# Expert rows added to the output in memory inside the loop, inverse roots on ScalarE, and a regrouped TensorE turn

**Profile.** One profiled execution on the slowest core, in us unless ns is written; L12 is line 12 of the kernel. 1 busy time (PEld: TensorE's weight loads), 2 busy tenths in 40 slices (PEclk: granted clock), 3 DMA queues, 4 the chain that ended last, 5 costly groups with the idle time before them and its releaser, 6 DMA issues.

```text
span 1447.4 us, 42805 instructions
## 1 busy us (share of the span) xinstructions
PE 1303.7 (90%) x15407; PEld 1219.0 (84%) x15408; DVE 1092.0 (75%) x1950; ACT 1039.5 (72%) x3316; POOL 959.3 (66%) x925
## 2 busy tenths in 40 slices
PE   5757999999999999999999999999999999999900
PEld 5736999899998999898989999899989998999800
DVE  7696777877777777877777777777787777777688
ACT  4655777878787787877787788787777778777700
POOL 6306777777777777776777777777777777777500
PEclk8968999999999999999999999999999999999955
DMA  9601112110121112111120112111111112011099
GB/s 302 237 0 55 38 36 65 59 36 29 33 94 33 33 36 65 54 36 35 60 65 29 33 36 86 37 36 36 59 61 36 33 62 66 30 34 36 27 339 361
DMA packets 68557, 102.67 MB, mean 71 GB/s; under 512 B 7592, under 2 KB 50096, under 8 KB 68528
## 3 DMA queue, kind: packets, MB, share of 16 engines
q1 hardware_dynamic: 47536, 60.33, 12.5%
q0 software_dynamic: 12288, 33.57, 7.4%
q10 hardware_dynamic: 8704, 8.39, 1.7%
HBM read 68.71 MB, written 33.55 MB: 71 GB/s over the span
## 4 chain that ended last, share of the span: by engine, by line
PE 74%; DVE 8%; issue 7%; DMA 4%; ACT 3%; POOL 3%; SPq 1%; DVEq 0%; POOLq 0%; ACTq 0%
PE hidden_ps L1067 23%; PE ffn_ps L1119 18%; PE attn_ps L967 12%; PE scores_ps L1105 4%; PE scores_ps L1147 4%; PE scores_ps L1126 3%; DMA out_dram<-raw 3%; ACT scratch L565 3%; PE scores_ps L1059 2%; PE scores_ps L1134 2%; PE hidden_ps L1053 2%; DVE scratch L787 1%; PE ffn_ps L1010 1%; POOL xy L420 1%; PE hidden_ps L996 1%
## 5 line engine op out<-in xcount | busy, mean ns | idle before, releaser
L565 ACT ACTIVATE scratch<-scores_ps,nmax 128x64 f32<-128x64 f32 x1024 | 303.7, 350 | 75.4 <-DVE nmax L840 75.4
L400 POOL TENSOR_TENSOR rms<-rms,minus_half 128x32 f32<-128x32 f32 x64 | 349.4, 5459 | 5.3
L1067 PE MATMUL hidden_ps<-gTh,w1h 128*128 128x256 f32 x1024 | 309.8, 303 | 1.5 <-issue 1.5
L1119 PE MATMUL ffn_ps<-w2h,hh 128*128 128x256 f32 x1024 | 289.0, 282 | 0.0
L1067 PE MATMUL hidden_ps<-gTl,w1h 128*128 128x256 f32 x1024 | 287.1, 280 | 0.0
L1067 PE MATMUL hidden_ps<-gTh,w1l 128*128 128x256 f32 x1024 | 286.8, 280 | 0.0
L1119 PE MATMUL ffn_ps<-w2h,hl 128*128 128x256 f32 x1024 | 283.2, 277 | 0.0
L1119 PE MATMUL ffn_ps<-w2l,hh 128*128 128x256 f32 x1024 | 283.1, 277 | 0.0
L565 ACT ACTIVATION_READ_ACCUMULATOR scratch<-scores_ps,nmax 128x1 f32 x1024 | 250.2, 244 | 0.0
L1067 PEld LDWEIGHTS hidden_ps<-gTh,w1h 128*128 128x128 f32 x1024 | 193.6, 189 | 14.3 <-issue 14.3
L760 DVE TENSOR_TENSOR hl<-hf,hh 128x512 fp32r<-128x512 f32 x256 | 181.1, 707 | 17.7 <-ACT hh L542 17.7
(11 more groups left out here) (182 smaller groups left out, 2997.6 us busy)
## 6 DMA issues: line engine op xcount, KB each, us to landing
raw<-in_L_ffn_W_dram SPq DMA_DIRECT2D x32, 512.0 KB, 4.0
xn_all<-in_L_attn_x_dram SPq DMA_DIRECT2D x16, 512.0 KB, 8.8
normed_rows<-xn_all SPq DMA_DIRECT2D x16, 512.0 KB, 6.4
xres<-in_L_attn_x_dram SPq DMA_DIRECT2D x64, 128.0 KB, 2.0
side<-expert_rows SPq DMA_DIRECT2D x16, 512.0 KB, 5.6
out_dram<-raw ACTq DMA_DIRECT2D x32, 256.0 KB, 6.0
hf<-expert_rows SPq DMA_DIRECT2D x8, 512.0 KB, 5.7
xy<-expert_rows SPq DMA_DIRECT2D x8, 512.0 KB, 5.7
```

What stands on the lines that cost most here:

```text
L400: step(nc.gpsimd.tensor_tensor(rms[:, :], rms[:, :], minus_half[:, :].to_broadcast([P, 2 * H]), ALU.pow), base)
L565: ex = nc.scalar.activation(e_sb[:, jj * DC + ag % DC, ag // DC, :], S[:, jj, ag * P:ag * P + WIN], ACT.Exp, bias=nmax[:, u:u + 1], accum_ ...
L1067: return MM(HB[:, q % 2, (f % 2) * UNIT:(f % 2 + 1) * UNIT], (w1h, w1l, w1h)[k][:, c, f * P:(f + 1) * P], (gTh, gTh, gTl)[k][:, c, :], sta ...
L1119: last = MM(FM[:, n * D:(n + 1) * D], h[:, c, rows], w[:, c, :], start=(c == 0 and k == 0), stop=(c == FCH - 1 and k == 2))
```

**Starting point.**

| what | value |
| --- | --- |
| median of 3 runs | 1450.5 us (1447.18 to 1452.9) |
| profiled execution: its own time, its span | 1449.2 us, 1447.4 us |
| busy share of the span: TensorE, VectorE, ScalarE, GpSimd | 90%, 75%, 72%, 66% |
| memory traffic over the span | 68.71 MB read, 33.55 MB written |
| granted TensorE clock, 170 to 1350 us | 1.00 of full speed |
| TensorE's waits for the staged tile (line 1010 for line 391), 200 to 1350 us | 13.6 us in 8 waits |
| one turn in the middle, scores to scores (698.78 to 717.28 us) | 18.5 us |

**Reference program.**

```python
xn = _layernorm(x)
x = x + attention(xn) + experts(xn)

def attention(xn):
    q, k, v = split_heads(xn @ wq + bq, xn @ wk + bk, xn @ wv + bv)
    q, k = rmsnorm(q, qn_w), rmsnorm(k, kn_w)          # t * rsqrt(mean(t*t) + eps) * w
    scores = q @ k.T / sqrt(16), masked to a window of 64
    # a row-wise log-fitness is added here; the softmax takes it out again
    return softmax(scores) @ v @ wo + bo

def experts(xn):
    vals, idx = top_k(xn @ Wr.T, 2)
    w = softmax(vals)
    order = argsort(idx.reshape(-1)); rev = order // 2
    chunks = xn[rev].reshape(8, 2048, 256)
    eo = gelu(chunks @ W1) @ W2
    return zeros.at[rev].add(eo * w.reshape(-1)[order])
```

**Modification.** The buffer of expert rows in memory and the stage that reads it back are gone. The output is started as a copy of the input, memory to memory. In every turn the finished expert rows are weighted (the two weights of a token travel with its normed row as two more columns) and added to the output in memory by indirect transfers with an addition: each unit sends its rows that are a token's first and those that are its second in two separate additions, each waiting for the one before; rows of the other kind are sent with a factor of zero to a token not otherwise in that addition. The attention's result is added in the same way, eight tiles at a time, once per expert, and the last tile at the end.

The inverse root of the mean squares moves from a power on GpSimd to a logarithm and an exponential on ScalarE with one refining step on VectorE. TensorE's turn is regrouped, and the values' projection gets another PSUM bank.

```diff
@@ output and rows in memory @@
-    xn_rows = nc.dram_tensor("normed_rows", [N, D], F32).ap()
-    expert_out = nc.dram_tensor("expert_rows", [ROWS, D], F32).ap()
+    xn_rows = nc.dram_tensor("normed_rows", [N, ROW], F32).ap()
...
+            for k in range(INIT):
+                sp.dma_start(out_flat[k], x_flat[k]).then_inc(s["out_begun"], 16)
@@ gpsimd @@
-                step(nc.gpsimd.tensor_tensor(rms[:, :], rms[:, :], minus_half[:, :].to_broadcast([P, 2 * H]),
-                                             ALU.pow), base)
...
+            def add_attention(first_tile, tiles):
+                nc.gpsimd.dma_start(ot[:, bass.ds(first_tile, tiles), :], xn_all[:, bass.ds(first_tile, tiles), 0:D],
+                                    accum_op=ALU.add).then_inc(s["attn_added"], 16)
...
+                wait("first_free", i + 1)
+                wait("first_evicted", i + 1)
+                add_rows(0, "first_added")
+                wait("y_evicted", i + 2)
+                if ahead >= 1:
+                    factors(i + 1)
                 if ahead >= 2:
                     next_toks(i + 2)
...
                     wait("gT_ps", i + 2)
+                    wait("factor_ready", i + 2)
                     gather(i + 2)
...
+                wait("first_added", (i + 1) * (16 * US))
+                if ahead >= 1:
+                    next_places(i + 1, 0, "first_free")
+                wait("second_free", i + 1)
+                add_rows(1, "second_added")
...
+            wait("second_added", NT * (16 * US))
+            wait("acc_done", NT + 1)
+            add_attention(NT - 1, 1)
@@ scalar @@
+            def root_start(t):
+                act.wait_ge(s["ss_ready"], t + 1)
+                nc.scalar.activation(log_ms[:, :], ss[:, :], ACT.Ln, bias=eps[:, :], scale=1.0 / DH).then_inc(s["log_ready"], 1)
+                act.wait_ge(s["log_ready"], t + 1)
+                nc.scalar.activation(rms[:, :], log_ms[:, :], ACT.Exp, scale=-0.5).then_inc(s["root_begun"], 1)
...
-            for g in range(GROUPS):
-                act.wait_ge(s["combined"], g + 1)
-                nc.scalar.dma_start(ot[:, g * GT:(g + 1) * GT, :], ost[:, g % OUT]).then_inc(stored[g % OUT], 16)
@@ vector @@
+            def refine_root(t):
+                dve.wait_ge(s["half_ready"], t + 1)
+                dve.wait_ge(s["root_begun"], t + 1)
+                step(V.tensor_tensor(root_t[:, :], half_ms[:, :], rms[:, :], ALU.mult), cur[0])
+                step(V.tensor_tensor(root_t[:, :], root_t[:, :], rms[:, :], ALU.mult), cur[0])
+                V.scalar_tensor_tensor(rms[:, :], root_t[:, :], 1.5, rms[:, :], ALU.subtract, ALU.mult).then_inc(s["rms_ready"], 1)
...
-            def expert_evicted(u):
+            def expert_rows(u, which, name, done):
                 dve.wait_ge(s["y_ps"], u + 1)
-                dve.wait_ge(s["y_free"], u + 1)
-                V.tensor_copy(ysb[:, :, :].rearrange("p n d -> p (n d)"), FM[:, :]).then_inc(s["y_evicted"], 1)
+                dve.wait_ge(s["factor_ready"], u + 1)
+                dve.wait_ge(s[name], u + 1)
+                V.tensor_tensor(yab[:, which, :, :], FM[:, :].rearrange("p (n d) -> p n d", n=US),
+                                factor[:, which * US:(which + 1) * US].unsqueeze(2).to_broadcast([P, US, D]), ALU.mult).then_inc(s[done], 1)
@@ vector, the end @@
-            for g in range(GROUPS):
-                dve.wait_ge(gathered[g % OUT], (g // OUT + 1) * 16)
...
@@ tensor @@
             def project_v(t):
-                split_product(M[:, 0:D], lambda c: xTh[:, c, :], lambda c: xTl[:, c, :],
+                split_product(S[:, 2, 0:D], lambda c: xTh[:, c, :], lambda c: xTl[:, c, :],
...
             def turn(e, i, first, last_turn, ahead=2):
+                pe.wait_ge(s["v_ready"], i + 1)
                 scores(i, first)
-                pe.wait_ge(s["v_ready"], i + 1)
+                pe.wait_ge(s["acc_done"], i + 1)
                 if ahead >= 1:
                     project_qk(i + 1)
                     transpose_rows(i + 1)
                 expert_pair(i, e)
-                transpose_exp(i, 0)
...
                     hidden(i + 1, 0)
+                transpose_exp(i, 0)
                 transpose_exp(i, 1)
                 if ahead >= 1:
-                    hidden(i + 1, 1, 0, HIDDEN // 2)
+                    hidden(i + 1, 1)
+                    hidden(i + 1, 2)
                 transpose_sums(i)
-                if ahead >= 1:
-                    hidden(i + 1, 1, HIDDEN // 2, HIDDEN)
                 values_product(i)
-                if ahead >= 1:
-                    hidden(i + 1, 2)
                 if ahead >= 2:
                     pe.wait_ge(s["y_evicted"], i + 2)
                     transpose_x(i + 2)
                 if ahead >= 1:
                     pe.wait_ge(s["l_kept"], i + 1)
                     transpose_qk(i + 1)
+                    hidden(i + 1, 3)
+                    pe.wait_ge(s["at_ready"], i + 1)
+                    project_v(i + 1)
                 project_out(i)
-                if ahead >= 1:
-                    hidden(i + 1, 3, 0, HIDDEN * 3 // 4)
-                    pe.wait_ge(s["acc_done"], i + 2)
-                    project_v(i + 1)
-                    hidden(i + 1, 3, HIDDEN * 3 // 4, HIDDEN)
```

More of the change, by code:

```diff
@@ L44, in attention_and_experts @@
     UE = (ROWS // NE) // UNIT
-    assert TB == UE and B == NE and WIN * 2 == P
+    assert TB == UE and B == NE and WIN * 2 == P and UE > 2 and US == TOPK
+    ROW = D + TOPK
+    ROOT_AT = 6
     HP = 4
@@ L98, in attention_and_experts @@
         rms = sb("rms", [P, 2 * H])
+        log_ms = sb("log_ms", [P, 2 * H])
+        half_ms = sb("half_ms", [P, 2 * H])
+        root_t = sb("root_t", [P, 2 * H])
+        eps = sb("eps", [P, 1])
         qz = sb("qz", [P, DC, 2, 2, WIN])
@@ L114, in attention_and_experts @@
         lsum = sb("lsum", [P, NU])
[L115 to L118, removed]
+        xg = sb("xg", [P, US, ROW])
+        side = sb("side", [P, 2, 1024])
+        yab = side[:, 0, :].rearrange("p (w n d) -> p w n d", w=2, n=US)
         gTh, gTl = sb("gTh", [P, DC, UNIT], F32R), sb("gTl", [P, DC, UNIT], F32R)
@@ L145, in attention_and_experts @@
         row_i = at[:, 0:P].bitcast(I32)
-        best = xy[:, 1].rearrange("p n d -> p (n d)")
-        m0, m1, key_max, gap, gap_e, total = [best[:, k * NT:(k + 1) * NT] for k in range(6)]
+        best = hf[:, 0, :]
+        m0, m1, rank0, rank1, gap_e, w0, w1, swap = [best[:, k * NT:(k + 1) * NT] for k in range(8)]
         key = arr(4).rearrange("p (n e) -> p n e", e=NE)
@@ L167, in attention_and_experts @@
         chosen = arr(3)[:, 0:P]
+        in_order = arr(3)[:, P:2 * P]
+        tok_f, low_tok, high_tok, sec_f = [arr(k // 4)[:, k % 4 * P:(k % 4 + 1) * P] for k in range(4)]
+        z_row, z_ones, z_diag = arr(1)[:, 0:P], arr(1)[:, P:2 * P], arr(1)[:, 2 * P:2 * P + 2]
+        z_kept = arr(1)[:, 3 * P:3 * P + 2]
+        shift_a, shift_b = arr(2)[:, 0:P], arr(2)[:, P:2 * P]
         def half_words(k):
@@ L272, in _ @@
             load_piece(0, 1)
+            sp.wait_ge(s["xn_high"], NG)
+            sp.wait_ge(s["weighted"], 1)
+            for g in range(NG):
+                sp.dma_start(xn_t[:, g * G4:(g + 1) * G4, :], xn_all[:, g * G4:(g + 1) * G4, :]).then_inc(s["xn_written"], 16)
             for k in range(2, PIECES):
@@ L275, in _ @@
                 load_piece(0, k)
[L278 to L307, removed]
-            for g in range(GROUPS):
[L309 to L314, removed]
+            with sp.Fori(1, NE) as e:
+                sp.wait_ge(s["w_split"], e * PIECES)
+                for k in range(2):
+                    load_piece(e, k)
+                for k in range(2):
+                    sp.wait_ge(s["w_split"], e * PIECES + k + 1)
+                    load_piece(e, k + 2)
+            sp.wait_ge(s["out_begun"], 16 * INIT)
+            sp.wait_ge(s["first_added"], 16 * US * NT)
+            sp.wait_ge(s["second_added"], 16 * US * NT)
+            sp.wait_ge(s["attn_added"], 16 * (NE + 1))
         @block.gpsimd
@@ L427, in _, with factors, next_places, add_rows @@
             steps[0] = 0
+            def factors(u):
+                wait("xg_loaded", (u + 1) * (16 * US))
+                nc.gpsimd.tensor_tensor(factor.rearrange("p (w n) -> p w n", w=2), xg[:, :, D:ROW].rearrange("p n w -> p w n"),
+                                        second[:, bass.ds(u, 1), :, :].rearrange("p o w n -> p (o w) n"), ALU.mult).then_inc(s["factor_ready"], 1)
+            def next_places(u, which, name):
+                nc.gpsimd.tensor_copy(places[which][:, :], target[:, bass.ds(u, 1), which, :].rearrange("p o n -> p (o n)")
+                                      ).then_inc(s[name], 1)
+            def add_rows(which, name):
+                for n in range(US):
+                    nc.gpsimd.indirect_dma_start(
+                        out=out_rows, out_offset=bass.IndirectOffsetOnAxis(ap=places[which][:, n:n + 1], axis=0),
```

(98 more changed lines are left out.)

173 lines of the change are left out of this document (91 added, 82 removed).

**Predicted.** The prediction took TensorE to set the loop's time and memory traffic the stage behind it. From 1450.5 us it took 54 off for the end, added 5 for the prologue and took 11 off for the loop: about 1390 us, range 1352 to 1420.

**After the run.** Run time went up by 1.5%.

The changed kernel takes 1473.03 us (median of 4 runs, 1471.67 to 1474.11) against 1451.13 us: a ratio of 1.0151, 95% interval 1.0136 to 1.0166. It is slower by 1.5%.

A forecast was written before the change was run, and what follows sets the result against it.

The forecast's parts named there:

- the end: Behind the loop: the last stage goes, about 18 of its 72 us remain, 54 us saved.
- the prologue: Before the loop: a chain of small VectorE steps and a transfer behind the order, about 5 us lost.
- the loop: The 64 turns: fewer plain-to-rounded changes and GpSimd's relief, against added VectorE work and new waits; 11 us gained, net.
- new waits of TensorE: In the loop: TensorE waits for the values, the exponentials and the residual, some tenths of a us each.
- the fewer changes between plain and rounded work: TensorE in the loop: four changes a turn from plain to rounded work instead of seven, 15 to 38 us saved.
- the added VectorE work: In the loop: about 1.6 us more VectorE work a turn, set against the gains.
- GpSimd's power: In the loop: GpSimd loses 5.46 us a turn, which should shorten TensorE's 13.6 us wait for the staged tile.
- The strongest rival: In the loop: additions landing in 7.5 us each make 20.1 us a turn against 18.5, about 1500 us; slower: chance 0.06.

**Why the prediction was wrong.**

The forecast was about 1390 us; the kernel took 1473.0 against 1451.1.

**The main cause.** TensorE set the turn before the change, when nothing kept it waiting in a plain turn, and does so no longer. In the new order the turn runs round a closed chain: scores, maxima, exponentials with the root's two instructions among them, table load, GELU, the third quarter of the hidden layer, the product with the values, the values' projection, its eviction by VectorE, and the scores again, which wait for it. A plain turn grew from 19.13 to 19.78 us: 0.56 us are the stretch in which the scores wait for the values, 0.14 us a dearer expert product, and all the rest gives back 0.05 us. The loop grew by 63.6 us, more than the 51.2 us that the last stage gave back.

That the chain sets the turn, and not TensorE's work, shows where only the place of the expert's operands was changed (96 unused bytes ahead of them): TensorE's pieces outside the wait for the GELU took 0.24 us less a turn, that wait took 0.19 us more, and the changed kernel still took 1475.4 us. Cutting the chain shows the rest. With the values projected earlier, the changed kernel took 1450.0 us, 23 us less. With the gather behind an expert's end also issued earlier, and the expert's operands put back to a cheap place, 1443.9 us. With the root's logarithm and exponential then left out of the loop, 1393.9 us, 50 us less again and 4% under the kernel before; that kernel leaves out a step that the result needs, so its time measures the chain and can't be had in this way.

**Right: the end.** 54 us were to be saved behind the loop, with two scattered additions and one last plain one left there; 51.2 were. The two last additions land in 3.7 us each, one behind the other; the attention's addition of 896 KB, which the forecast did not name, lands in 9.1 us, 1.3 of them behind the start of the last product with the values.

**Right in direction, too small: the prologue.** A loss of 5 us was forecast, 12.7 came in the profiled run. The small steps were counted, but not that the store of all normed rows has to wait for the weights that travel with them. It begins at 85 us instead of 28, and the first gather waits for it until 119 us instead of going on at 108.

**Wrong: the loop, and this decided.** Between the forecast (60 us less) and the two profiles (25 us more) lie 85 us, and 75 of them are the loop's: 11 us less were forecast, 63.6 us more came. The step "new waits of TensorE for the values, the exponentials and the residual, some tenths of a us each ... I count 11 us gained in the loop, net" failed. It did not follow from its own terms: three new waits of only 0.2 us in 64 turns make 38 us, as much as the highest figure for the fewer changes between plain and rounded work (15 to 38 us), and the added VectorE work had no price. The saving from three changes fewer between plain and rounded work was sized well, at its lower end: 0.24 to 0.6 us a turn was forecast, and with nothing but the new order put into the kernel before, the turn outside the wait for the values shrank by 0.27. But that one kernel lost 0.56 us a turn to the wait for the values, and took 1474.5 us against 1452.3. The forecast added up TensorE's work, and set the waits against it as small terms. In the changed kernel they stand one behind the other on a path that closes through VectorE and ScalarE, and that path is longer than TensorE's work.

**Not seen: the boundaries.** Of the loop's 63.6 us, 23 lie around the ends of the experts, for which the forecast had no term. It left out the attention's addition, once per expert. GpSimd issues in order, waits about 9 us for it, and only then issues the next gather; TensorE waited 15.6 us in 7 turns. Behind four of these waits TensorE's granted clock stood at 0.50 for 3.4 us. With the gather issued first, both were gone and the changed kernel took 1460.1 us, 13 us less. In the expert's last turn the sums of squares are late, and since the logarithm stands among the exponentials and waits for them (1.58 us in the turn looked at), those behind it are late too.

**Half right: GpSimd's power.** Taking 5.46 us a turn from GpSimd did end TensorE's wait for the staged tile (13.6 us in 8 turns of the loop before; still 12.6 us with the new order alone, gone in the changed kernel with either order). But in the other turns nothing had waited for GpSimd, and the 0.57 us that replace the power on ScalarE stand on the chain in every turn.

**The strongest rival as it was named did not happen.** Additions that take 7.5 us each to land were feared, which would have made 20.1 us a turn; the second addition lands in 3.7 to 3.9 us, and TensorE waits for none of them. The 18.5 us of a turn before, against which the 20.1 were held, is itself too small: the scores that were read at 698.78 us start at 698.23, so that turn took 19.05 us, and a plain turn 19.13.

**The two halves of the change.** With the old order of the turn put back the changed kernel still took 1473.7 us, and by its trace VectorE's second eviction then delays the inverse sums, for which TensorE's next transposes come 0.55 us later in each turn. The new order is needed for the added work, and costs as much as it hides.

What stays open: how much the root costs in the changed kernel itself, since it was left out only where the other waits were gone already; and the prologue's loss, which was read from the traces and not taken out.

**What to carry to other kernels.**

Before counting a regrouped order as a gain, follow each of its pieces once round the turn to itself, through every engine: the longest such loop is the turn, whatever the busiest engine saves. Work moved from an idle engine to a busier one is free only if it is not put among the instructions that the busiest engine waits for; an instruction that may itself wait does not belong in the middle of such a series. And where an engine that issues in order has to wait for a long transfer, let it first issue what others will need.

**What the runs showed of the hardware.**

The place of a matmul's operands on chip changes its cost. Thirty-two unused bytes per partition in front of the gathered rows and the hidden layer, and nothing else, made the kernel before 1.1% slower (1467.5 against 1450.3 us); one expert matmul of 256 columns went from 113.8 to 118.7 ns. In the changed kernel it was 116.8 ns, 120.0 with 32 bytes more, and with 96 bytes more the whole product fell from 5.69 to 5.55 us in the median turn. Of these five kernels (the one before and the changed one, each without and with 32 bytes more, and the changed one with 96) the two cheap ones had the hidden layer and the second weights 64 bytes apart modulo 128. That distance alone doesn't decide, though: at it, a turn's matmuls took either about 113.5 or 117.8 ns, and both in one kernel (117.8 ns in 1 of 64 turns of the kernel before, in 20 of the changed kernel with the 96 bytes, and in 61 of the kernel that also projects the values earlier, gathers earlier and leaves out the root). What chooses between the two is open, and so is the rule. The Trainium skill, "TensorE: Matmul & The Clock Gate", in "Step-by-step: what each phase is for", says that TensorE reads the streaming operand and the weights through two independent ports and that throughput is purely the number of columns; here the same 256 columns cost 4% more in another place, and the measurement decides.

The additions' traffic, by contrast, cost TensorE nothing that shows: with the DMA engines busy for 0.37 of the loop instead of 0.15, the expert's product took 5.54 us in the changed kernel with the values earlier, the gather earlier and the 96 bytes, as against 5.55 us before the change. The Trainium skill, "SBUF — State Buffer", in "Terms", says that DMA and engine accesses use separate ports and can't conflict; these two numbers agree.

With the additions, 56 GB/s instead of 46 take more than twice the DMA engines' busy share, 0.35 instead of 0.15, and an issue with an addition holds GpSimd for 1.6 us, where the plain scatter took 1.07.
